# A two-layer transformer kernel: row maxima written into the query stacks by DMA without a transpose, and a few pieces of stages 1 and 2 in another order

### What does this kernel compute?

```python
xn = layernorm(x)                                   # x: 2048 x 256, 16 heads of 16
x = x + linear_attention(xn) + moe_ffn(xn)          # layer 0
xn = layernorm(x)
x = x + attention(xn) + ternary_ffn(xn)             # layer 1, the attention causal:
    scores = einsum('bhqd,bhkd->bhqk', q, k)
    scores = where(causal, -inf, scores)
    ctx = softmax(scores / sqrt(16)) @ v
    out = ctx @ W_o.T + b
```

### What was edited?

The maxima no longer pass through TensorE and ScalarE. SyncE waits for the reduced maxima `mall` and issues eight transfers per step, each one column of `mall` (128 partitions, one element of four bytes on each) to 128 elements of row 63 or 127 of the query stack. The maxima aren't negated any more: the key stack's row 63 holds -1 in place of 1. The reduction into `mall` waits until the row of two steps before has landed. The tile `mT`, the transpose and the copy are gone, and so is their share in the PSUM banks.

In stages 1 and 2: the second "v" product pair gets bank 0; the statistics and the normalisation of the next block stand one down-projection later; in the last block of stage 1 the halving of the layer norm's gains is a piece of its own, earlier; "comb" and the second "out" stand between later FFN pieces; one weight split ("w2", 6) stands behind the fourth FFN piece of layer 1. In stage 3, the closing pieces of two query blocks come one batch later.

```diff
@@ stage1_plan
-                if b + 2 < NB and i < 2:
-                    plan += [[("ls", b + 2)], [("ln", b + 2), ("xb", b + 2)]][i]
+                if b + 2 < NB and i in (1, 2):
+                    plan += [[("ls", b + 2)], [("ln", b + 2), ("xb", b + 2)]][i - 1]
...
-    plan += [("ffn", b, 3), ("ffn", b, 4), ("kv", b), ("kvx",), ("qT", 0, 0), ("qT", 0, 1), ("ffn", b, 5), ("comb", b)]
-    plan += [("out", 0, 0), ("out", 0, 1), ("ffn", b, 6), ("ffn", b, 7), ("ffn", b, MS), ("oT", 0, 0), ("oT", 0, 1)]
+    plan += [("ffn", b, 3), ("lnh",), ("ffn", b, 4), ("kv", b), ("kvx",), ("qT", 0, 0), ("qT", 0, 1), ("ffn", b, 5)]
+    plan += [("out", 0, 0), ("ffn", b, 6), ("out", 0, 1), ("ffn", b, 7), ("comb", b), ("ffn", b, MS), ("oT", 0, 0), ("oT", 0, 1)]
@@ stage2_plan
-        plan += [("w2d",), ("w2", 6)] if b == 0 else []
+        plan += [("w2d",)] if b == 0 else []
...
-        plan += gated(b, 4) + [("k", b, 1), ("st", b, 1)] + gated(b, 5) + nxt["wo"] + nxt["wo'"]
+        plan += gated(b, 4) + ([("w2", 6)] if b == 0 else []) + [("k", b, 1), ("st", b, 1)] + gated(b, 5) + nxt["wo"] + nxt["wo'"]
@@ stage3_plan
-                        extras += [(batch + CT_LATER, x) for x in finish(j)]
+                        extras += [(batch + CT_LATER + (j in FINISH[:2]), x) for x in finish(j)]
@@ share_banks
-        if kind not in ("sx", "sxd", "mx", "mt", "ct", "fa", "fb", "dm"):
+        if kind not in ("sx", "sxd", "mx", "ct", "fa", "fb", "dm"):
@@ build
-            eng.wait_ge(S[f"m_row{s % 2}"], 32 * (s // 2 + 1))
+            eng.wait_ge(S[f"m_row{s % 2}"], 128 * (s // 2 + 1))
...
+            elif s[0] == "v" and s[1] < NB - 1:
+                banks_of[s] = (0,)
@@ SyncE
-                    wait(sp, "m_neg", step)
-                    for e in range(2):
-                        sp.dma_start(qs[s % NSTK][64 * e + ROWS - 1:64 * (e + 1), :].bitcast(F32),
-                                     mT[TPB * e:TPB * (e + 1), s % 2, :].bitcast(F32)).then_inc(S[f"m_row{s % 2}"], 16)
+                    wait(sp, "m_all", ("mr", j, p))
+                    for c in range(2 * TPB):
+                        row = 64 * (c // TPB + 1) - 1
+                        sp.dma_start(qs[s % NSTK][row:row + 1, tiles(c % TPB)].bitcast(F32), mall[:, s % 2, c:c + 1])\
+                            .then_inc(S[f"m_row{s % 2}"], 16)
@@ TensorE
+                        if pair == 1 and b < NB - 1:
+                            wait(pe, "col_lo", ("k", b, 1))
...
+                        if b and step[2] == 0:
+                            wait(pe, "nat_free", ("v", b - 1, 1))
...
-                elif kind == "mt":
-                    _, j, p = step
-                    wait(pe, "m_all", ("mr", j, p))
-                    wait_bank(pe, step)
-                    pe.transpose(bank_of(step)[0:2 * TPB, 0:P], mall[:, TURN[j, p] % 2, :], ident[:])\
-                        .then_inc(S["m_turned"], 1)
@@ ScalarE
-                elif kind == "mt":
...
-                    act.activation(mT[:, s % 2, :], bank_of(step)[0:2 * TPB, 0:P], ACT.Copy, scale=-1.0)\
-                        .then_inc(S["m_neg"], 1)
@@ VectorE
-                        wait(dve, "m_turned", ("mt", *STEPS[s - 2]))
+                        wait_row(dve, s - 2)
                     dve.tensor_reduce(mall[:, s % 2, :], mxp[:, s % 2, :, 0:j + 1], AX_X, ALU.max).then_inc(S["m_all"], 1)
@@ kernel
-        "pad": np.tile((np.arange(PAD) == PAD - 1).astype(f32)[None, :, None], (HEADS, 1, T)),
+        "pad": np.tile(-(np.arange(PAD) == PAD - 1).astype(f32)[None, :, None], (HEADS, 1, T)),
```

More of the change, by code:

```diff
@@ L58 @@
 LAG = 3
-RING = ("mx", "mt", "ct", "fa", "fb")
 CT_LATER = 2
@@ L126 @@
     "kv": [("kv_done", 1)],
+    "lnh": [("ln_halved", 2)],
     "comb": [("gap", 1), ("egap", 1), ("comb_step", 3)],
@@ L170 @@
     "w2d": [("down_scaled", 1)],
-    "kvx": [("kv_raw", 1), ("kv_hi", 1), ("kv_lo", 1), ("ln_halved", 2)],
+    "kvx": [("kv_raw", 1), ("kv_hi", 1), ("kv_lo", 1)],
     "qT": [("T2_done", 1), ("T2_hi", 1), ("T2_lo", 1)],
@@ L394 @@
     "mr": [("m_all", 1)],
-    "mt": [("m_turned", 1), ("m_neg", 1)],
+    "mt": [],
     "dm": [],
@@ L505, in build @@
         junk = sb("junk", [P, 4, BLK], BF16, early, RIGHT)
-        mT = sb("mT", [2 * TPB, 2, P], F32R, early, RIGHT)
         mxp = sb("mxp", [P, 2, 2 * TPB, NB], F32, early, RIGHT)
@@ L614, in build @@
                      "out": "nat_free", "wo": "nat_free", "v": "nat_free", "d1": "nat_free",
-                     "mx": "mx_red", "mt": "m_neg", "ct": "cx_norm", "fa": "fin_lo", "fb": "fin_sum",
+                     "mx": "mx_red", "ct": "cx_norm", "fa": "fin_lo", "fb": "fin_sum",
                      "dm": "ffn_added", "f1": "h2_raw", "sx": "p_exp{}", "sxd": "p_exp{}"}
@@ L1289, in _ @@
                     wait(dve, "kv_done", last("kv"))
-                    dve.wait_ge(S["const_in"], 16 * 3)
                     kv = bank_kv[:, 0:D].rearrange("p (h e) -> p h e", h=2)
@@ L1295, in _ @@
                     low(kvb[:, LO], kvr[:], kvb[:, HI], "kv_lo")
+                elif kind == "lnh":
+                    dve.wait_ge(S["const_in"], 16 * 3)
                     dve.tensor_scalar(lng[:], lng[:], 0.5, None, ALU.mult).then_inc(S["ln_halved"], 1)
@@ L1312, in _ @@
                     wait(dve, *(("T2_done", ("xT", b - 1, 1)) if b else ("T_done", last("T"))))
-                    wait(dve, "ln_halved", ("kvx",))
+                    wait(dve, "ln_halved", ("lnh",))
                     normalise_gain(lambda t: o[:, tiles(t, D)], lambda t: on[:, 2 * pair + t, :], lng[:], lnb[:], 2,
```

### What does the profiler show before the change?

How to read it: one execution, slowest core, us unless ns; L and a number is a source line. 1 busy time by engine, 2 the same in 40 slices (tenths; PEclk the granted TensorE clock), 3 DMA queues, 4 the chain that set the end, 5 groups by cost and what they waited for, 6 DMA issues and landing times.

```text
span 844.3 us, 16638 instructions
## 1 busy us (share of the span) xinstructions
PE 792.6 (94%) x5944; PEld 547.7 (65%) x5944; DVE 655.1 (78%) x1576; ACT 442.0 (52%) x946; POOL 232.3 (28%) x286
## 2 busy tenths in 40 slices
PE   4889999999897999998899999999999999999997
PEld 4678888898786888885655556555554555555545
DVE  4777876668667676767689998999999899999733
ACT  4341423323333232322277766777776677777884
POOL 0665755535344252422111111111010000000021
PEclk9899999999899899999999999999999999999999
DMA  9600000003021222652333331344443043111101
GB/s 318 236 1 2 0 2 0 1 1 120 1 80 46 75 75 76 163 149 75 113 77 88 76 76 52 83 109 109 103 111 74 25 102 78 40 27 26 26 2 52
DMA packets 27874, 60.60 MB, mean 72 GB/s; under 512 B 3216, under 2 KB 11920, under 8 KB 26704
## 3 DMA queue, kind: packets, MB, share of 16 engines
q1 hardware_dynamic: 27792, 59.54, 25.3%
HBM read 44.71 MB, written 18.74 MB: 75 GB/s over the span
## 4 chain that ended last, share of the span: by engine, by line
PE 45%; DVE 4%; issue 2%; ACT 1%; DMA 0%; ACTq 0%; DVEq 0%
PE bank L958 17%; PE bank L919 7%; PE pairA L919 4%; PE pairB L919 4%; PE bank L936 3%; DVE mxp L1385 2%; PE pairB L936 2%; PE pairA L936 2%; PE bank L576 2%; ACT pr L1120 1%; DVE junk L1391 1%; PE pairB L576 1%; PE bank L967 1%; PE pairA L967 0%; DVE cx L1418 0%
## 5 line engine op out<-in xcount | busy, mean ns | idle before, releaser
L958 PE MATMUL bank<-pr,vv 128*32 128x256 f32 (+1 forms) x2304 | 164.3, 373 | 2.0 <-ACT cxT L1130 2.0
L1120 ACT ACTIVATE pr<-bank 128x512 f32<-128x512 f32 (+3 forms) x268 | 139.0, 544 | 51.7 <-PE bank L936 47.7
L1545 POOL TENSOR_SCALAR_AFFINE_SELECT pr<-pr 128x256 f32<-128x256 f32 x128 | 50.6, 406 | 375.4 <-ACT pr L1120 375.1
L1120 ACT ACTIVATE pr<-pairA 128x512 f32<-128x512 f32 (+3 forms) x192 | 101.3, 545 | 28.1 <-PE pairA L936 24.4
L1385 DVE TENSOR_REDUCE mxp<-bank 128x1 f32<-128x512 f32 x167 | 112.1, 683 | 4.7 <-PE bank L919 4.4
L958 PEld LDWEIGHTS bank<-pr,vv 128*32 128x32 f32 x2304 | 65.8, 109 | 69.8 <-issue 31.1
L1120 ACT ACTIVATE pr<-pairB 128x512 f32<-128x512 f32 (+3 forms) x180 | 95.6, 542 | 21.9 <-PE pairB L936 18.3
L1385 DVE TENSOR_REDUCE mxp<-pairB 128x1 f32<-128x512 f32 x109 | 73.3, 683 | 3.5 <-PE pairB L919 3.3
L1385 DVE TENSOR_REDUCE mxp<-pairA 128x1 f32<-128x512 f32 x108 | 72.7, 683 | 2.3 <-PE pairA L919 2.1
L1391 DVE CUSTOM_DVE_ANT_0 junk<-bank,cmask 128x256 bf16<-128x256 f32 (+3 forms) x120 | 59.6, 511 | 9.0 <-PE bank L919 8.1
L1500 POOL TENSOR_TENSOR hT<-hr,hT 128x512 fp32r<-128x512 f32 x36 | 46.5, 1292 | 69.2 <-ACT hT L1029 69.2
(11 more groups left out here) (222 smaller groups left out, 1802.0 us busy)
## 6 DMA issues: line engine op xcount, KB each, us to landing
scr_k<-qks SPq DMA_DIRECT2D x24, 256.0 KB
qs_early<-scr_q SPq DMA_DIRECT2D x44, 126.0 KB
scr_q<-qks SPq DMA_DIRECT2D x18, 256.0 KB
ks_late<-scr_k SPq DMA_DIRECT2D x12, 384.0 KB
ks<-scr_k SPq DMA_DIRECT2D x8, 512.0 KB
ks_late<-scr_k SPq DMA_DIRECT2D x8, 512.0 KB
qs_late<-scr_q SPq DMA_DIRECT2D x20, 126.0 KB
ks<-scr_k SPq DMA_DIRECT2D x8, 256.0 KB
```

The lines of the kernel that those rows point to most:

```text
L958: mm = pe.matmul(bank[0][32 * c:32 * c + 32, lo - hf * 2 * P:2 * P], vv[:, kt, 2 * p + e, :], pr[:, g % 4, e, lo:(hf + 1) * 2 * P], start= ...
L1120: act.activation(pr[:, g % 4, e, off:], bank_of(step, e)[:, off:], ACT.Exp, scale=QK_SCALE)\
L1545: pool.affine_select(out=square, in_=square, compare_op=ALU.is_ge, fill=0.0, base=0, pattern=[[0, 2], [1, P]], channel_multiplier=-1).then ...
```

### How long did it take before?

| | |
|---|---|
| median of 3 runs | 845.28 us (843.78 to 846.51) |
| the profiled execution | 846.04 us, span 844.3 us |
| granted TensorE clock, share of full | 0.988 |
| PE busy | 792.6 us (94%) |
| PE weight loads (PEld) busy | 547.7 us (65%) |
| DVE busy | 655.1 us (78%) |
| ACT busy | 442.0 us (52%) |
| POOL busy | 232.3 us (28%) |
| DMA packets, share of 16 engines | 27874, 25.3% for the queue of the kernel's own transfers |

### Did it help?

The kernel needs nearly the same time, 0.48% less.

| | before | after |
|---|---|---|
| median | 845.14 us (8 runs) | 841.24 us (8 runs, 839.06 to 843.98) |
| ratio | | 0.9952 (0.9936 to 0.9967): 4.1 us less (2.8 to 5.4) |
| profiled execution, its span | 846.04, 844.3 us | 842.13, 840.3 us |
| granted TensorE clock | 0.988 | 0.986 |
| PE busy | 792.6 us | 789.4 us |

What follows compares the result with a forecast made beforehand. From 405 us on, TensorE's own stream of score and context products was taken as the bound. 845.3 - 6.4 (transposes) - 1.0 (moved pieces) = 838, rounded up some 0.5 us for late rows: 838.5 us, range 832 to 848.

Steps and rivals of the forecast that it cites:

- The moved pieces take back about 1 us: Before 405 us: moved splits, earlier gain halving, output piece between FFN pieces and freed bank recover about 1 us of TensorE's waits.
- Each transpose costs 0.20 us, 6.4 us in all: From 405 us on: removing 32 transposes from TensorE's stream saves about 0.20 us each, 6.4 us on the path.
- The rows land in time nearly everywhere, in spite of 5.0 us of SyncE's time per step: Attention steps, every 12.9 us: eight issues at 0.627 us take 5.0 us; some 0.5 us added for late rows near the end.
- The forecast's rival, issues of 1.5 us: Short steps of query block 0: 12 us of queue per step, late rows, about 852 us; chance of slower 0.15.

### Why the total came out near the forecast though two of its three terms did not

The forecast was 838.5 us; measured were 841.24 us, 4.1 us less than before (2.8 to 5.4) where 6.8 (845.3 - 838.5) were expected. Faster was right, the sum behind it was not. That the total came near is luck: one term came out 4.7 us too small, and a stall of about 5 us that the forecast did not have took the difference back.

**Main cause.** The kernel is faster because of the orders and the bank of stages 1 and 2. With these alone, transposes kept, it took 838.89 us, 5.7 us less; with the maxima's transfers (and two query blocks' closing pieces one batch later) alone it took 847.74 us, 3.4 us more. The transfers are a gain only once a stall on an output tile is out of the way: with four output tiles, and the orders as before, they gave 841.4 us, 3.2 us less.

**The moved pieces take back about 1 us.** This is the step that failed most: they took back 5.7 us (4.1 to 7.2). The forecast looked at TensorE's waits from 195 to 405 us only. The part that works alone lies ahead of that: with the normalisation of a later block moved by one down-projection the kernel took 842.12 us, 2.6 us less, and two waits of TensorE, 0.8 us near 73 us and 1.2 us near 124 us, were gone. The last block's order alone removed a 2.9 us wait at 212 us, and the time was 844.23 us, no measurable change; the bank and the weight split alone gave 1.1 us, with an interval that reaches none. Whether the three gain more together than the 4.0 us of their sum stays open. The forecast also left the clock out: in the kernel before the granted clock is 0.86 and 0.83 in the windows from 200 and from 260 us; in the changed kernel it is 1.00 and 0.91. But that difference is not a fixed part of the gain. With the same new orders and four output tiles the windows from 220 and from 260 us are at 0.92 and 0.83, and that kernel is the fastest of all.

**Each transpose costs 0.20 us, 6.4 us in all.** The mechanism and the price at the place were right, the sum was too big. At 31 of the 32 transposes of the kernel before, the next product starts 0.20 us after the transpose does. But where the output stores are kept out of the way, the stretch of attention from the first to the last context copy, with 30 of the transposes, takes 399.2 us instead of 404.0 at the same clock of 1.00: 4.8 us, or 0.16 us for each. So over 1 us of what was taken out came back elsewhere in the stretch. It also holds the changed banks and the closing pieces one batch later; which of them gives it back was not separated. Each transpose issued a second time cost 0.07 to 0.10 us, but that is no price for a single one: behind another transpose it holds the next start up for 0.11 us only. The Trainium skill, "TensorE: Matmul & The Clock Gate", section "Part 4: PE-mode transpose", has a transpose of 128x128 in bf16 at about 275 ns in one kernel's context; the trace has 273 ns for this one of 128x8 in float32. But neither is the price in a stream where it overlaps its neighbours.

**The rows land in time nearly everywhere, in spite of 5.0 us of SyncE's time per step.** For the rows this was right: eight issues take 4.98 us, a column lands 2.1 us after its issue, and TensorE waited for a row at most once, 0.7 us. The forecast's rival, issues of 1.5 us, fell: they take 0.60 us. What was missed is who else stands in that queue. An output store ready at 513.19 us was issued at 516.84, behind the eight transfers and four loads, and took 4.4 us to land where the median store took 1.7. VectorE waited 4.62 us for it, TensorE 4.25 us, and then the clock fell to 0.50. With four output tiles instead of two and nothing else, the changed kernel took 836.23 us instead of 841.24: this stall costs 5.0 us. With the orders left as before the same step turns 847.74 into 841.4 us. By the traces the stretch of attention is 6.5 us longer with the stall, so beside TensorE's wait of 4.25 us the lower clock cost 2.3 us at most, less than the 3.4 us of clock that are missing in those windows. What makes the store's tile come too late is shown only in part. Between the write and the landing lie 3.65 us until the issue and 4.4 us from there on. And the fourth output piece, which needs the tile, comes right behind the third in the changed kernel, where 3.4 us lie between them before. A run with the store ahead of the transfers, or with the closing pieces where they were, was not made. The Trainium skill, "DMA: Bandwidth & Descriptors", section "Anatomy of one DMA — SWDGE (gpsimd) path", says that a semaphore wait happens on the issuing sequencer before dispatch. No such wait held this store up: the issues ahead of it follow one another within 0.1 us, so it was their issuing time.

**The end of the kernel.** From the last context copy to the end it takes 11.4 us after and 10.0 before, on the same pieces, the granted clock 0.85 and 1.00. With four output tiles and both other parts it is 11.1 us at 0.82. But with the transfers alone and two output tiles it is 11.3 us at a clock of 1.00: there VectorE waits 2.0 us for an output store. So the lower clock is not the only way in which this part gets longer, and why it does with the transfers and not without stays open.

**The books.** By the two traces: 7.1 us gained up to the first context copy, 4.8 us by the transfers within the attention, 6.5 us lost again to the stall (405.7 against 399.2 us), 1.4 us lost at the end: 4.0 us, the difference of the spans. The first term holds some luck of the clock. Four traces with the old orders reached this copy at 428.0 to 432.1 us, the three with all the new ones at 423.0 to 424.6: never less than 3.4 us apart, and 6.1 us on average.

### What carries over to other kernels?

Before adding many short transfers to a queue, list what else is issued from it and which engine waits for the last of those with the fewest buffers: here 5 us of issuing per step cost TensorE at most one wait of 0.7 us for a row, but an output store with two tiles came too late, and one more pair of tiles was worth 5.0 us. Read the waits over the whole kernel, not only near the pieces that the diff seems to be about. The clock that is missing behind a wait is the most that its fall can cost, not what it does cost: here 3.4 us were missing and 2.3 us at most were lost. The gap that a small operation leaves in a stream is its price at that place; the whole stream can give part of it back (0.20 us a place, 0.16 us in the time), and a doubling can price it too low, because one behind its like leaves a smaller gap. Before a gain in one stretch is given to one piece, compare several traces with the same order there: here they differed by up to 2.5 us.

### What did the runs show of the hardware?

- One and the same order of work gave different clocks in different traces. With the old order of the last block of stage 1, a wait of TensorE of 2.9 us near 212 us was followed by a window at 0.72 in the kernel before and by none below 1.00 in the kernel with transfers and four output tiles. With the transposes doubled the clock had already fallen (0.76 from 200 to 210 us, behind a wait of 1.4 us), and there was no wait near 212 us: TensorE came to the same product at 214.96 us by itself, where it started at 215.17 us after the wait before.
- A 128x8 transpose in float32 lasts 273 ns, and the next start follows 0.20 us behind it if it is a score product, 0.11 us if it is another such transpose.
- A store of an output tile (128x256 in float32) landed 1.7 us after its issue at the median; right behind four stack loads it took 4.4 us.
- A transfer of 128 elements of four bytes, one from each partition, to one row takes SyncE 0.60 us to issue (median, up to 1.79) and lands 2.1 us later. 36,352 more packets raised the DMA engines' share from 25.3% to 28.0% only.
- The granted clock differs from run to run of one kernel, and the time follows: the changed kernel took 839.06 us at 0.992 and 843.98 us at 0.982.
- Removing a wait does not have to remove the fall of the clock near it: in the one trace of the last block's order alone it only came one window later (0.86 at 200 to 220 us became 1.00, and 0.97 at 220 to 240 us became 0.91).
